# A layer with a selective scan: transform products dealt out anew over TensorE's units, and the threshold search written out with a table of bits

## The chip, the cores and the metric

The kernel runs on one NeuronCore of one Trainium2 chip. The metric is the device time of one execution in microseconds (us), as the median of the runs shown. The names of the engines are TensorE (PE; its weight loads are PEld), VectorE (DVE), ScalarE (ACT), GpSimd (POOL) and SyncE (SP, which issues most DMAs).

## The reference, cut to what matters

The input is 16 sequences of 256 tokens with 128 features, float32. Two layers follow each other. Layer 0 adds a bidirectional selective scan (with a Fourier branch) and a mixture of eight experts to its normalised input; layer 1 adds a delta-rule attention and a feed-forward part. The change touches the scan and the routing of layer 0 alone.

```
# scan part, for each of two directions, 256 channels x 16 states
x     = silu(causal_conv(x))
delta = softplus(dt @ dtproj + bias);  dA = exp(delta * A);  dBu = delta * B * x
h     = dA * h + dBu                   # over 256 tokens
y     = sum over the 16 states of h * C, + D * x,  times silu(z)
# Fourier branch, added to y
xf = fftn(x);  xc = silu(conv5(concat(xf.real, xf.imag)) + bias)
v  = abs(ifftn(complex(xc)) * max(silu(z)));  out_f = (v - mean(v)) / sqrt(var(v) + 1e-5)
# routing of the experts
w, idx = softmax(top2(x @ Wr + br));   each expert keeps its 640 largest w
```

## The kernel before, in words

The program runs stage by stage, with all engines meeting between two stages: `norm_input`, `moe_route`, `moe_experts`, `mamba_fft` (the scan stage), `moe_combine`, `layer1`. No stage reaches into the next, so a time won in one moves all that follows it.

**`moe_route`.** For each expert VectorE finds the threshold that 640 weights reach, two bits of the float at a time, in 15 steps. A step makes three candidates from the threshold and `bits[:, 0]` (L995), compares all weights with them (L996), counts (L998), has TensorE add the counts over the partitions (L910, matmul into `psC`), turns the sums into masks with `bits[:, 1]` (L1000, L1001), sets the bits (L1003, three instructions) and shifts `bits` right by two (L1004). The steps are a hardware loop. `link` lets each VectorE instruction wait for the one before. Between the sums TensorE works on `fold` (L905, eight instructions, the folded weights of the Fourier convolution): from step 5 on one `fold` stands behind each sum, and the next sum waits in TensorE's queue behind it. ScalarE evicts each fold (L932). GpSimd clears `zeros`, `ones` and `bits` at the start (L938 to L942); SyncE waits for these before it issues the store of zeros and the loads of the next stages' weights. The last sum (L916) and what follows have no fold behind them.

**`mamba_fft`.** A turn handles two sequences; there are 8 turns (the first and the last are written out, six are a hardware loop). A turn has 16 units: direction r = unit // 8, a group of 4 states, a half c of the channels. For unit `un`:

- ScalarE: `decays(e)` (L500, two per unit, two instructions each) writes exp(delta*A) into `dA`, one of two buffers, so `decays(e)` waits for the scan two back.
- VectorE: two scans (L721), then `drive(un + 1)` (L714, the next unit's inputs), and in odd places `halve` (L727, adds halves of an even unit's result so that TensorE has 2 rather than 4 products).
- GpSimd: `weigh` (L402, two instructions of 128x1024) multiplies by `crow` once `drive` or `halve` has been done. At four units of a turn it also fetches expert outputs (L408 to L412), at four others it weighs and stores them (L418 to L422).
- TensorE in unit s: `total(un = s - 2)` (L651; L644 at un 0, 1, 8, 9) sums the states into `psY`; the jobs of `JOB_AT` (L601: projections for the next scans, through the single buffer `psG`); and `FFT_STEPS[s]` products of the Fourier branch (L617, L619, through the single buffer `psF`).
- The Fourier branch has 14 stages: two forward transforms (2 products each), four convolutions (10 each), four inverse transforms of one axis (4 each), four of the other axis (4 of half size each); 76 products. ScalarE evicts each stage (L506, L511 with L514, a SiLU over all, after the last convolution, L517, L519) at a place in its queue that `ends` works out from `FFT_STEPS`. Between convolutions and inverse transforms VectorE has `fold(i)` (L756 to L760), after the scans of unit `FOLD`.
- The end of a pair of sequences lies in the next turn's units 1 to 3 (`END_DVE`): `y` from `psY` (L733), `V` (L735), then, after ScalarE's square root (L526), the variance (L738 to L743), after the next root (L530) the scaling (L746 to L750).

`evict` of the jobs `DE` (L474 to L481) makes delta, which the scans of the other direction need. Where ScalarE changes between exp, SiLU, logarithm and root, a table load (ACT_TABLE_LOAD) stands in its queue.

## Time and profile before

| | |
|---|---|
| time, median of 3 runs | 2558.19 us (2556.44 to 2562.94) |
| profiled execution | 2562.55 us, its span 2560.8 us |
| busy: PE, DVE, ACT, POOL | 2005.1, 1924.6, 1153.2, 1048.3 us |
| scans of the scan stage | 373.8 to 1628.8 us |
| threshold search | 53.5 to 131.6 us |

Times in the rows are from the start of the span. A row of the timeline has its start, its length, the engine, the line, what is written and read, how many instructions were merged into it, and in brackets how long the engine had been idle and who ended that.

### The profile page before, as it was taken

The page shows a single profiled execution, that of the slowest core. Times are in us where ns is not written, and L with a number is a line of the kernel's source. Part 1 is how long each engine was busy: PE and PEld are TensorE (multiplying, and loading weights), DVE is VectorE, ACT ScalarE, POOL GpSimd, SP SyncE. Part 2 cuts the span into 40 slices and gives each one's busy share as a digit, 9 for nine tenths or more (in the row PEclk, how much of TensorE's full clock was granted, in tenths as well). Part 3 has the DMA queues.
Part 4 walks back from the last instruction along what each step waited for, and adds up shares of the span by engine and source line. Part 5 has one row for each costly group of instructions (what it writes and reads, how often), then busy time and mean ns, then how long its engine had stood idle before and what let it go on. Part 6 is the DMA issues. An engine that isn't in the chain of part 4 may idle for free. (4 is left out here: it accounts for less than half of the span.)

```text
span 2560.8 us, 27131 instructions
## 1 busy us (share of the span) xinstructions
PE 2005.1 (78%) x8841; PEld 1222.3 (48%) x8841; DVE 1924.6 (75%) x1922; ACT 1153.2 (45%) x1989; POOL 1048.3 (41%) x680
## 2 busy tenths in 40 slices
PE   3611959989899898997989988502899999999996
PEld 3300823334333343343433433201688887887886
DVE  5720037998989989898998989667678777877866
ACT  2000445655556555565565654233334434443432
POOL 0045006656756567566675666401122113113121
PEclk9955979999999999999999999755899999999998
DMA  7001322333323333233322423062000000000000
GB/s 275 9 18 53 113 105 94 126 113 127 122 96 136 105 132 117 99 141 113 127 104 102 148 110 112 25 175 74 13 1 22 20 0 20 20 0 20 16 3 15
DMA packets 110373, 206.44 MB, mean 81 GB/s; under 512 B 10504, under 2 KB 87491, under 8 KB 93296
## 3 DMA queue, kind: packets, MB, share of 16 engines
q1 hardware_dynamic: 104432, 196.16, 21.9%
q0 software_dynamic: 5888, 9.61, 1.9%
q8 instruction: 29, 0.48, 0.1%
q14 instruction: 24, 0.20, 0.0%
HBM read 181.98 MB, written 27.26 MB: 82 GB/s over the span
## 5 line engine op out<-in xcount | busy, mean ns | idle before, releaser
L402 POOL TENSOR_TENSOR m_h<-m_h,m_crow 128x1024 f32<-128x1024 f32 x256 | 596.0, 2350 | 441.2 <-DVE m_h L714 291.1
L721 DVE TENSOR_TENSOR_SCAN m_h<-m_dA,m_h 128x1024 f32<-128x1024 f32 x256 | 571.7, 2275 | 59.3 <-ACT m_dA L500 54.6
L651 PE MATMUL m_psY<-m_h,mc_ident 128*128 128x512 f32 x768 | 369.8, 619 | 59.6 <-DVE m_h L727 55.2
L500 ACT ACTIVATE m_dA<-m_delta,m_negA 128x510 f32<-128x510 f32 x512 | 325.7, 678 | 141.0 <-DVE m_h L721 139.7
L714 DVE TENSOR_TENSOR m_h<-m_brow,m_dx 128x2048 f32<-128x2048 f32 x128 | 339.8, 2655 | 7.5 <-PE m_psY L651 7.1
L617 PE MATMUL m_psF<-m_G,mc_wf 128*128 128x512 f32 x640 | 298.1, 613 | 6.2 <-ACT m_Z L511 6.2
L651 PEld LDWEIGHTS m_psY<-m_h,mc_ident 128*128 128x128 f32 x768 | 149.1, 197 | 246.0 <-issue 170.6
L1541 PE MATMUL a_bank<-a_XT,a_M 128*128 128x128 f32 (+1 forms) x1536 | 199.1, 273 | 35.3 <-DVE a_XT L1884 34.5
L617 PEld LDWEIGHTS m_psF<-m_G,mc_wf 128*128 128x128 f32 x640 | 122.2, 195 | 177.8 <-issue 165.0
L1541 PEld LDWEIGHTS a_bank<-a_XT,a_M 128*128 128x128 f32 (+1 forms) x1536 | 173.4, 183 | 55.3 <-DVE a_XT L1884 50.7
L1541 PE MATMUL a_bank<-a_QT,a_X 128*128 128x128 f32 (+1 forms) x1536 | 174.3, 267 | 0.0
L1741 ACT ACTIVATE a_QT<-a_bank 128x256 f32<-128x256 f32 x192 | 74.3, 387 | 214.5 <-PE a_bank L1541 214.5
L1541 PEld LDWEIGHTS a_bank<-a_QT,a_X 128*128 128x128 f32 (+1 forms) x1536 | 165.5, 183 | 3.2 <-ACT a_QT L1741 3.2
L1505 POOL TENSOR_TENSOR a_bd<-a_fm,lc_masks 128x1024 f32<-128x1024 f32 x32 | 76.3, 2411 | 158.2 <-ACT a_fm L1741 158.2
L1884 DVE COPY_PREDICATED a_XT<-lc_levels,a_bank 128x256 f32<-128x256 int32 x192 | 96.8, 537 | 57.2 <-DVEq L1882 20.6
L601 PE MATMUL m_psG<-m_xnp,mc_wk 128*128 128x512 f32 x256 | 125.5, 635 | 12.5 <-DMA m_xnp<-xnT_scratch 9.0
L1511 POOL TENSOR_TENSOR a_xres<-a_xres,lc_lng 128x512 f32<-128x512 f32 x8 | 10.2, 1271 | 292.7 <-DVE a_xres L1948 292.7
L952 POOL DMA_INDIRECT slots_scratch<-r_xbuf,r_ibuf x64 | 62.6, 979 | 137.4 <-issue 134.6
L617 PE MATMUL m_psF<-mc_dft,m_ZF 128*128 128x512 f32 x256 | 118.3, 605 | 0.3 <-DVE m_ZF L760 0.3
L601 PE MATMUL m_psG<-m_u,mc_xp 128*64 128x512 f32 (+1 forms) x128 | 74.0, 708 | 49.8 <-ACT m_dt L465 49.0
L412 POOL DMA_INDIRECT m_chosen<-rows_scratch,m_index x64 | 81.1, 1268 | 35.8 <-POOLq L410 26.1
L601 PEld LDWEIGHTS m_psG<-m_xnp,mc_wk 128*128 128x128 f32 x256 | 52.5, 209 | 87.3 <-issue 75.3
(326 smaller groups left out, 3354.7 us busy)
## 6 DMA issues: line engine op xcount, KB each, us to landing
m_brow<-bc_scratch SPq DMA_DIRECT2D x64, 1024.0 KB, 4.8
m_crow<-bc_scratch SPq DMA_DIRECT2D x64, 1024.0 KB, 4.7
cr_convw<-in_convw SPq DMA_DIRECT2D x1, 5120.0 KB, 23.1
e_w<-in_w SPq DMA_DIRECT2D x16, 256.0 KB, 2.9
slots_scratch<-r_zeros SPq DMA_DIRECT2D x1, 2560.0 KB, 10.0
e_xs<-slots_scratch SPq DMA_DIRECT2D x8, 320.0 KB, 5.1
rows_scratch<-e_ys POOLq DMA_DIRECT2D x8, 320.0 KB, 4.4
xrows<-in_x SPq DMA_DIRECT2D x4, 512.0 KB, 5.3
```

What stands on the lines that cost most here:

```text
L402: pool.tensor_tensor(hs, hs, crow[:, g % 2, 2 * k:2 * k + 2, :], ALU.mult).then_inc(hc_done, 1)
L412: pool.indirect_dma_start(chosen[:, k, :], None, rows_dram, bass.IndirectOffsetOnAxis(ap=index[:, k, :], axis=0)).then_inc(gathered, 16)
L500: ins = act.activation(dA[:, e % 2, n, :, 1:], dr, ACT.Exp, scale=negA[:, r, k:k + 1])
L601: mm = pe.matmul(out, lhsT=lhsT, rhs=rhs, start=start, stop=stop)
L617: mm = pe.matmul(psF[:], lhsT=lhsT, rhs=rhs, start=n == 0, stop=n == len(mms) - 1)
L651: mm = pe.matmul(psY[:, c, :], lhsT=ident[:], rhs=turned(h[:, un % NB, n, :]), start=False, stop=un >= 14 and n == last - 1)
L714: dve.tensor_tensor(h[:, un % NB], brow[:, g % 2], dx[:, r, c, :].unsqueeze(1).broadcast_to([P, 4, ROW]), ALU.mult).then_inc(dbu_done, 1)
L721: dve.tensor_tensor_scan(hq, dA[:, k].rearrange("p n s l -> p (n s l)"), hq, 0.0, ALU.mult, ALU.add).then_inc(scan_done, 1)
L1505: ins = pool.tensor_tensor(bd[:, ck, s], rows, own, ALU.mult)
L1541: return pe.matmul(out, lhsT=lhsT, rhs=rhs, start=start, stop=stop, **kw)
L1741: return act.activation(out, in_, ACT.Copy)
L1884: return dve.copy_predicated(cols_h(T, 1 << k, t), mask.bitcast(I32), source)
```

## The change

Four things. `FFT_STEPS` has other numbers with the same sum, 76, so that each unit of a turn has about the same number of products; the places of ScalarE's evictions follow from it. `FOLD` goes from 8 to 10. The first part of `finish` (`y` and `V`) becomes `take`, which stands at the end of unit 1, behind `drive(2)` and `halve(0)`, not ahead of them. And the threshold search is written out: `bits` holds the masks of all 15 steps (made by GpSimd at the start, 90 memsets in place of 6), the shift and the loop go.

```diff
--- before.py
+++ after.py
@@ -202,7 +202,7 @@
     ROW = 2 * L
     UNITS, NB = 16, 4
 
-    FFT_STEPS = [4, 3, 7, 7, 7, 6, 6, 4, 0, 4, 4, 4, 4, 6, 6, 4]
+    FFT_STEPS = [4, 3, 3, 4, 8, 4, 7, 6, 5, 0, 0, 6, 8, 8, 5, 5]
     PRE = (0, 2, 4, 6, 8, 10, 12, 14)
     with ExitStack() as ctx:
         sb, ps, sem = makers(nc, ctx, "m")
@@ -281,7 +281,7 @@
                 e = int(np.searchsorted(limits, n))
                 ends[j] = e + 1 - (limits[e] - n) / FFT_STEPS[e]
         assert max(ends.values()) <= UNITS
-        PARTS1, PARTS0, MAXZ, FOLD = 5, 14, 9, 8
+        PARTS1, PARTS0, MAXZ, FOLD = 5, 14, 9, 10
         END_ACT, END_DVE = (2.05, 3.05), (1, 2, 3)
 
         with nc.Block() as block:
@@ -726,13 +726,15 @@
                     hs = h[:, un % NB]
                     dve.tensor_tensor(hs[:, 0:2, :], hs[:, 0:2, :], hs[:, 2:4, :], ALU.add).then_inc(pre_done, 1)
 
-                def finish(i, s):
+                def take(i, s):
                     if s == END_DVE[0]:
                         wait(sum_done, i * UNITS + UNITS)
                         wait(job_ready, seq(i, OUT) + 1)
                         dve.tensor_tensor(y[:], psY[:], sz[:], ALU.mult).then_inc(y_taken, 1)
                         wait(fft_evicted, i * FJOBS + FJOBS)
                         dve.tensor_tensor(V[:], Z[:, :, 0, :], Z[:, :, 1, :], ALU.add).then_inc(z_taken, 1)
+
+                def finish(i, s):
                     if s == END_DVE[1]:
                         dve.wait_ge(mod_ready, i + 1)
                         link(dve.tensor_reduce(stat[:, 2, :], V[:], AX.X, ALU.add))
@@ -785,6 +787,8 @@
                             halve(i, s - 1)
                         if s == 0 and has_last and UNITS - 1 in PRE:
                             halve(i - 1, UNITS - 1)
+                        if has_last:
+                            take(i - 1, s)
                     dve.sem_clear(dve_step)
                     done[0] = 0
 
@@ -805,6 +809,7 @@
                 if UNITS - 1 in PRE:
                     halve(NPAIR - 1, UNITS - 1)
                 for s in END_DVE:
+                    take(NPAIR - 1, s)
                     finish(NPAIR - 1, s)
 
 
@@ -836,7 +841,8 @@
         pos = sb("pos", [P, 2, NT], I32)
         m, w = sb("m", [P, 3, NT]), sb("w", [P, 3, NT])
         kept, dest = sb("kept", [P, 2, NT]), sb("dest", [P, 2, NT])
-        bits = sb("bits", [P, 2, 3, NE], I32)
+        STEPS = 15
+        bits = sb("bits", [P, STEPS, 2, 3, NE], I32)
         thr, cand, acc = sb("thr", [P, NE], I32), sb("cand", [P, 3, NE], I32), sb("acc", [P, 3, NE], I32)
         t3, cnt3 = sb("t3", [P, 3, NT, NE]), sb("cnt3", [P, 3, NE])
         cnt, need, first = sb("cnt", [P, NE]), sb("need", [P, NE]), sb("first", [P, NE])
@@ -937,9 +943,10 @@
                     pool.sem_clear(semaphore)
                 pool.memset(zeros[:], 0.0).then_inc(const_ready, 1)
                 pool.memset(ones[:], 1.0).then_inc(const_ready, 1)
-                for k, (added, step) in enumerate(((1, 1), (2, 3), (3, 1))):
-                    pool.memset(bits[:, 0, k, :], added << 28)
-                    ins = pool.memset(bits[:, 1, k, :], step << 28)
+                for i in range(STEPS):
+                    for k, (added, step) in enumerate(((1, 1), (2, 3), (3, 1))):
+                        pool.memset(bits[:, i, 0, k, :], added << 28 - 2 * i)
+                        ins = pool.memset(bits[:, i, 1, k, :], step << 28 - 2 * i)
                 ins.then_inc(const_ready, 1)
                 pool.wait_ge(slots_zeroed, 16)
                 with pool.Fori(0, NT // (2 * G)) as i:
@@ -990,20 +997,17 @@
 
                 dve.wait_ge(const_ready, 3)
                 dve.sem_clear(step_done)
-                with dve.Fori(0, 15) as i:
-                    done[0] = 0
-                    link(dve.tensor_tensor(cand[:], thr[:].unsqueeze(1).broadcast_to([P, 3, NE]), bits[:, 0], ALU.bitwise_or))
+                done[0] = 0
+                for i in range(STEPS):
+                    link(dve.tensor_tensor(cand[:], thr[:].unsqueeze(1).broadcast_to([P, 3, NE]), bits[:, i, 0], ALU.bitwise_or))
                     link(dve.tensor_tensor(t3[:], key[:].unsqueeze(1).broadcast_to([P, 3, NT, NE]),
                                            cand[:].bitcast(F32).unsqueeze(2).broadcast_to([P, 3, NT, NE]), ALU.is_ge))
                     dve.tensor_reduce(cnt3[:], t3[:].rearrange("p k n e -> p k e n"), AX.X, ALU.add).then_inc(count_ready, 1)
                     dve.wait_ge(count_summed, i + 1)
                     link(dve.tensor_scalar(acc[:], psC[:], float(CAP), -1.0, ALU.is_ge, ALU.mult))
-                    link(dve.tensor_tensor(acc[:], acc[:], bits[:, 1], ALU.bitwise_and))
+                    link(dve.tensor_tensor(acc[:], acc[:], bits[:, i, 1], ALU.bitwise_and))
                     for k in range(3):
                         link(dve.tensor_tensor(thr[:], thr[:], acc[:, k, :], ALU.bitwise_xor))
-                    link(dve.tensor_scalar(bits[:], bits[:], 2, None, ALU.logical_shift_right))
-                    dve.sem_clear(step_done)
-                done[0] = 0
                 thrf = over_n(thr[:].bitcast(F32))
                 link(dve.tensor_tensor(gt[:], key[:], thrf, ALU.is_gt))
                 dve.tensor_reduce(cnt[:], by_e(gt[:]), AX.X, ALU.add).then_inc(count_ready, 1)
```

On VectorE in unit 1 of a turn in the loop, before (the scans read SCALAR_TENSOR_TENSOR here; L714 is `drive`, L727 `halve`):

```order
L721 SCALAR_TENSOR_TENSOR m_h<-m_dA,m_h 128x1024
L719 REGISTER_ALU
L721 SCALAR_TENSOR_TENSOR m_h<-m_dA,m_h 128x1024
L291 ISA x2
L733 TENSOR_TENSOR m_y<-m_psY,m_sz 128x1024
L291 ISA
L735 TENSOR_TENSOR m_V<-m_Z 128x1024
L291 REGISTER_ALU
L711 ISA
L714 TENSOR_TENSOR m_h<-m_brow,m_dx 128x2048
L727 TENSOR_TENSOR m_h<-m_h 128x1024
```

and now:

```order
L721 SCALAR_TENSOR_TENSOR m_h<-m_dA,m_h 128x1024
L719 REGISTER_ALU
L721 SCALAR_TENSOR_TENSOR m_h<-m_dA,m_h 128x1024
L291 REGISTER_ALU
L711 ISA
L714 TENSOR_TENSOR m_h<-m_brow,m_dx 128x2048
L727 TENSOR_TENSOR m_h<-m_h 128x1024
L291 ISA x2
L733 TENSOR_TENSOR m_y<-m_psY,m_sz 128x1024
L291 ISA
L735 TENSOR_TENSOR m_V<-m_Z 128x1024
```

`y` and `V` have moved behind `drive(2)` and `halve(0)`.

On ScalarE in units 2 and 3 of the same turn, before (L468 evicts a projection, L511 the first convolution, L530 is the root for the variance, L500 the decays of unit 4, L474 the first part of delta):

```order
L468 ACTIVATE m_bc<-m_psG 32x512
L504 REGISTER_ALU
L511 ACTIVATE m_Z<-m_psF,mc_small 128x512
L530 ACT_TABLE_LOAD
L530 ACTIVATE m_stat<-m_stat 128x4
L494 REGISTER_ALU
L500 ACT_TABLE_LOAD
L500 ACTIVATE m_dA<-m_delta,m_negA 128x2x255 x2
L494 REGISTER_ALU
L500 ACTIVATE m_dA<-m_delta,m_negA 128x2x255 x2
```

and now:

```order
L468 ACTIVATE m_bc<-m_psG 32x512
L530 ACT_TABLE_LOAD
L530 ACTIVATE m_stat<-m_stat 128x4
L494 REGISTER_ALU
L500 ACT_TABLE_LOAD
L500 ACTIVATE m_dA<-m_delta,m_negA 128x2x255 x2
L494 REGISTER_ALU
L500 ACTIVATE m_dA<-m_delta,m_negA 128x2x255 x2
L451 REGISTER_ALU
L474 ACTIVATE m_tmp<-m_psG,mc_small 128x512
```

The eviction of the first convolution no longer stands ahead of the root; it has moved behind delta.

On ScalarE around the SiLU over all four convolutions (L514), before:

```order
L451 REGISTER_ALU
L486 ACT_TABLE_LOAD
L486 ACTIVATE m_sz<-m_psG 128x512
L504 REGISTER_ALU
L511 ACTIVATE m_Z<-m_psF,mc_small 128x512
L514 ACTIVATE m_Z<-m_Z 128x2048
L494 REGISTER_ALU
L500 ACT_TABLE_LOAD
L500 ACTIVATE m_dA<-m_delta,m_negA 128x2x255 x2
L494 REGISTER_ALU
L500 ACTIVATE m_dA<-m_delta,m_negA 128x2x255 x2
```

and now:

```order
L463 ACT_TABLE_LOAD
L463 ACTIVATE m_u<-m_psG,mc_small 128x512
L504 REGISTER_ALU
L511 ACTIVATE m_Z<-m_psF,mc_small 128x512
L514 ACTIVATE m_Z<-m_Z 128x2048
L494 REGISTER_ALU
L500 ACT_TABLE_LOAD
L500 ACTIVATE m_dA<-m_delta,m_negA 128x2x255 x2
L494 REGISTER_ALU
L500 ACTIVATE m_dA<-m_delta,m_negA 128x2x255 x2
```

The last convolution and the SiLU now stand one unit later: ahead of them is the SiLU of the next pair's projection (L463), and the decays right behind them are those of unit 10, where they were those of unit 9.

## Rows read from the trace of the kernel before

**Rows 1.** Waits of VectorE, 539 to 1494 us: total, times, longest.
```profile
DVE m_h L721 <- ACT m_dA L500: 39.9, 14, 4.5
DVE m_ZF L756 <- ACT m_Z L514: 21.7, 6, 4.0
DVE m_y L733 <- PE m_psY L651: 20.1, 7, 3.3
DVE m_stat L746 <- ACT m_stat L530: 11.2, 6, 1.9
```

**Rows 2.** Busy time by stretch, six turns: engines, granted clock, DMA share.
```profile
859.00:1017.00 158.00, 138.75 (x334) 60.10 (x333) 144.17 (x80) 92.92 (x127) 100.23 (x58) 0.97 0.35 118
...
sum 955.00, PE 841.54 PEld 362.72 DVE 858.11 ACT 556.22 POOL 604.22; mean PE 140.26 PEld 60.45 DVE 143.02 ACT 92.70 POOL 100.70
```

**Rows 3.** Timeline of VectorE, parts of one turn and of the first.
```profile
842.79 4.46 DVE L721 TENSOR_TENSOR_SCAN m_h<-m_dA,m_h 128x1024 f32<-128x1024 f32 x2
...
859.21 1.23 DVE L733 TENSOR_TENSOR m_y<-m_psY,m_sz 128x1024 f32<-128x1024 f32 x1 [3.32 <-PE m_psY L651]
...
863.68 1.22 DVE L727 TENSOR_TENSOR m_h<-m_h 128x1024 f32<-128x1024 f32 x1
...
898.69 4.47 DVE L721 TENSOR_TENSOR_SCAN m_h<-m_dA,m_h 128x1024 f32<-128x1024 f32 x2 [2.46 <-ACT m_dA L500]
...
934.84 1.22 DVE L756 TENSOR_TENSOR m_ZF<-m_Z 128x1016 f32<-128x1016 f32 x1 [2.76 <-ACT m_Z L514]
...
409.14 2.29 DVE L714 TENSOR_TENSOR m_h<-m_brow,m_dx 128x2048 f32<-128x2048 f32 x1 [7.12 <-PE m_psY L651]
```

**Rows 4.** Timeline of VectorE and GpSimd where both read the same memory.
```profile
983.53 4.66 POOL L402 TENSOR_TENSOR m_h<-m_h,m_crow 128x1024 f32<-128x1024 f32 x2
...
985.65 3.62 DVE L703 TENSOR_TENSOR m_delta<-m_delta,m_dx 128x1024 f32<-128x1024 f32 x1
```

**Rows 5.** Timeline of TensorE in that turn.
```profile
855.48 3.60 PE L651 MATMUL m_psY<-m_h,mc_ident 128*128 128x512 f32 x8
...
871.18 2.75 PE L601 MATMUL m_psG<-m_u,mc_xp 128*32 128x512 f32 x4 [4.23 <-ACT m_dt L465]
...
919.10 5.31 PE L617 MATMUL m_psF<-m_G,mc_wf 128*128 128x512 f32 x12
924.25 3.60 PE L651 MATMUL m_psY<-m_h,mc_ident 128*128 128x512 f32 x8
```

**Rows 6.** Timeline of ScalarE in that turn.
```profile
880.98 0.69 ACT L511 ACTIVATE m_Z<-m_psF,mc_small 128x512 f32<-128x512 f32 x1 [6.34 <-PE m_psF L617]
...
932.90 1.91 ACT L514 ACTIVATE m_Z<-m_Z 128x2048 f32<-128x2048 f32 x1
934.83 1.28 ACT L500 ACT_TABLE_LOAD   x1
936.12 2.52 ACT L500 ACTIVATE m_dA<-m_delta,m_negA 128x510 f32<-128x510 f32 x4
```

**Rows 7.** Waits of VectorE in the search, 53 to 132 us.
```profile
DVE r_cand L995 <- DVE r_bits L1004: 9.6, 14, 0.8
```

**Rows 8.** Timeline of one search step, of the folds, and of GpSimd's masks.
```profile
125.66 0.57 DVE L1003 TENSOR_TENSOR r_thr<-r_thr,r_acc 128x8 int32<-128x8 int32 x3
126.27 0.19 DVE L1004 TENSOR_SCALAR r_bits<-r_bits 128x48 int32<-128x48 int32 x1
127.14 0.18 DVE L995 TENSOR_TENSOR r_cand<-r_thr,r_bits 128x24 int32<-128x24 int32 x1 [0.68 <-DVE r_bits L1004]
...
83.66 5.35 PE L905 MATMUL r_psW<-cr_convw,r_spec 128*128 128x512 f32 x8
...
125.03 3.68 PE L905 MATMUL r_psW<-cr_convw,r_spec 128*128 128x512 f32 x8
...
34.89 0.10 POOL L941 MEMSET r_bits<- 128x8 int32 x1
...
35.07 0.10 POOL L942 MEMSET r_bits<- 128x8 int32 x1
```

## The prediction

> **What bounds the kernel now.** I read the waits of VectorE first, then the busy times by stretch, then the timelines of one turn engine by engine. The six turns of the loop take 955 us, 159.2 each; in them VectorE is busy 143.0 and TensorE 140.3 of a turn [rows 2]. VectorE has nothing to do for 16.2 us a turn, and 93 of the 97 us come under four names: scans that wait for `decays`, the folding of Z that waits for ScalarE's SiLU, `y` that waits for TensorE's sums, and the reciprocal that waits for the root [rows 1]. So VectorE sets the pace, and it loses a tenth to three engines that come late. Behind ScalarE's lateness is TensorE: ScalarE sat 6.34 us for the first convolution, with the root and the decays of unit 4 in its queue behind it [rows 6]. TensorE gives a product of 512 columns every 0.86 us (919.10 to 924.25 for six) [rows 5].
>
> In the search VectorE waits for nothing but its own chain: after the shift it takes 0.68 us to the next candidate, 9.6 us in 14 steps [rows 7].
>
> **The search.** From the end of L1003 (125.66 + 0.57 = 126.23) to the next L995 (127.14) are 0.91 us: a hand-over, the shift of 0.19, and the loop's end [rows 8]. Written out, one hand-over of 0.04 stays (126.23 to 126.27), so 0.87 falls away, 14 times: 12.2 us. The loop's entry gives some 0.5 more. Against it stands TensorE. A step goes from about 5.15 to 4.28 us, and a fold (3.68 us) and a sum must fit in. Warm they do, by some 0.3 us. The first fold takes 5.35 [rows 8]; a sum would stand 1.2 us behind it. The last fold stands ahead of L916 as before, so the last step's gain is not had. Search: 12.2 + 0.5 - 1.2 = 11.5 us less. Masks: GpSimd makes six in 0.18 us, one each 0.036 [rows 8], so 84 more take 3.0 us; SyncE issues the store of zeros and the loads 3 us later, hidden since the first to need them, step 4's spectrum, comes near 74 us and the loads land near 69. If each took its full 0.10 it would be 8.7 us and the cover nearly gone, 2 us late at worst.
>
> **The scan stage: the ledger.** In products of 512 columns (half-size ones as halves, the output job as 2), TensorE has in units 0 to 15: before 10, 11, 14, 14, 9, 12, 9, 9, 6, 12, 11, 10, 7, 7, 5, 6; now 10, 11, 10, 11, 10, 10, 10, 11, 11, 8, 7, 12, 11, 9, 4.5, 6.5. The sum, 152 or 131 us, stays. No table load is added in a turn of the loop. Follow one turn from its first scan (842.79, time 0) [rows 3].
>
> *Unit 1.* `y` comes at 16.4, since TensorE ends the sums then [rows 3, 5]. Before, VectorE stood 3.3 us. Now `drive(2)` (2.2) and `halve(0)` (1.1) fill that, `y` and `V` (2.3) follow, and the scans of unit 2 begin at 18.8 where they began at 22.0. Gain 3.2. The price is nothing if GpSimd leaves `V` alone (below).
>
> *Unit 3.* The root is ahead of the first convolution in ScalarE's queue, so the 1.9 us of its wait go. The scans of unit 4 begin near 42, not 46.4.
>
> *Unit 5.* Its decays stand behind delta, delta behind the two `DE` jobs, and those behind three products in place of seven: 3.4 us earlier. Now the first convolution's eviction (0.7) stands between delta and the decays. The scans begin near 52, not at 55.9; VectorE still waits some 3 us there, as the 2.46 before [rows 3].
>
> *Units 6 to 9.* With 10 to 11 products TensorE keeps up with the decays; the wait at unit 7 (up to 4.5 [rows 1]) and the one for Z at unit 8 (up to 4.0 [rows 1]) go. VectorE would be ready for unit 10 near 94, before it began at 106.3.
>
> *Unit 10.* Here it is given back in part. TensorE ends the first convolution near 47; to the end of the last it has 52 products, 44.8 us, and some 2 us of waits for evictions: 93.8. Behind that in ScalarE's queue stand the eviction 0.7, SiLU 1.9, table load 1.28 and two decays 1.3 [rows 6]: the scans of unit 10 cannot begin before 99. A new wait of 5 us, but 7.2 us earlier than before. Folding (2.5) now comes after it, so unit 11 is 5.1 us earlier.
>
> *Units 11 to 15.* The third and fourth inverse transforms' evictions stand behind delta in ScalarE's queue; TensorE waits 4 us there, and the scans of unit 14 some 2 us for decays behind it. In exchange GpSimd is done when the inputs of unit 14 come, which in this turn cost 3.62 rather than 1.2 [rows 4]. The turn ends at about 152.3 where it ended at 158.4. TensorE no longer sits 6.6 us before the next turn, which is where its clock fell (granted 0.97 in the mean [rows 2]), so the turns that had longer stalls (160) gain more: I take 152.6 against the mean of 159.2, 6.6 a turn, 40 us for six. The first turn has a wait of 7.12 for TensorE behind seven products that become three [rows 3]: 5 us. The last has no jobs for a next pair, so TensorE is not late at unit 10, but two more table loads: 6 us. Scan stage: 51 us less. The walk's hand-overs are rounded; 2 us a turn of error is 16.
>
> **The sum.** 2562.6 of the profiled execution, less 11.5 and 51, is 2500.1. That execution was 4.4 above the median, so 2496.
>
> **Two rules against rows.** VectorE's L703 was issued at 985.65 and took 3.62 us, 2.4 more than its usual, exactly to the end of GpSimd's two products (983.53 + 4.66) and its own 1.2 [rows 4]. The Trainium skill, SBUF — State Buffer (SBUF: two separate sides), says that a VectorE instruction with two SBUF inputs and a GpSimd instruction shut each other out for the whole instruction; the row agrees. By it `y` (one input in PSUM) is free and `V` is not: the second rival is priced on that mechanism. ScalarE's exp begins at 936.12, right at the end of its table load (934.83 + 1.28 = 936.11) [rows 6]. The Trainium skill, ScalarE: Activation LUTs (What ACT_TABLE_LOAD costs), adds a drain of 1.38 us to each load; with it the wait at unit 10 would grow by 1.4, 10 us over the turns, and the sum be 2506. The row shows no such drain, and I go by the row.
>
> **The rivals.**
> *TensorE becomes the bound* (2515 to 2545). From unit 3 to 8 it has no slack in my walk, and a product at half clock costs 0.86 more. After an idle 4.23 us, four instructions took 2.75 where others took 1.9 [rows 5]. If such falls, or waits for the single buffers, cost it 4 us more before unit 10, the scans there begin at 103 and the turn gains 2.5: 20 us in all, 2527. For: the even ledger leaves it no light unit before 9. Against: most of its waits before were for ScalarE, which is earlier now.
> *`V` is shut out.* `halve(0)` now frees GpSimd before `V` is issued. If its two products (4.66) start ahead of `V`, the scans of unit 2 begin near 22.4, and the 3.2 us of seven turns are lost: 2518. Against: in unit 0's queue GpSimd has the index copy and two fetches between, which end near 18.6.
> *Slower.* The chain at unit 10, last convolution, SiLU, table, decays, decides alone from a TensorE that is 7 us later there than I have it (101, not 94): the scans of unit 10 come no sooner than before, the folding and the evictions behind delta then stand on top, 2.5 us and more a turn. At 10 us late the turn is 3 us longer than before, 24 in all less the search's 11.5: 2570. It needs TensorE at half clock for over ten products.
> *More than forecast.* The wait at unit 10 shrinks where ScalarE has its eviction in time: 3 us more a turn, 2472.
>
> **Chances.** The walk as it stands, 2480 to 2513: 0.52. The bound or the lock, 2513 to 2545: 0.26. More, below 2480: 0.10. Near nothing, 2545 to 2566: 0.06. Slower: 0.06. A measurement of this kernel tells 0.3% from no change, 7.7 us, so faster means below 2550.5: 0.88; same 0.06; slower 0.06. The range leaves a tenth on either side: 2474 to 2536; the likeliest alone has 2480 to 2513.
>
> **What will show it.** Right: search steps of some 4.3 us, no wait of L995; `y` without a wait and unit 2's scans 18.8 us into a turn; no wait of the reciprocal; a single wait of about 5 us at unit 10, for `decays`, behind L514; turns of 151 to 154 us. Wrong: a wait of `V`'s engine between L733 and the next scan; waits of over 7 us at unit 10, with TensorE's waits gone; more stretched L714 (over 3 us) as GpSimd falls behind a faster VectorE; a sum in the search that waits for a fold at every step.

## The result: 2534.7 us, and the profile after

The kernel after takes 2534.72 us (median of 4 runs, 2530.61 to 2537.48) where the one before takes 2559.93 beside it (4 runs, 2556.44 to 2562.94). The ratio is 0.9901, with a 95% interval of 0.9881 to 0.9921: 25 us less, where 62 were forecast. That lies just inside the prediction's wide range (2474 to 2536) and outside its likeliest (2480 to 2513). The profiled executions differ by 28.6 us (2562.55 and 2533.99). The scans of the scan stage begin 15.3 us earlier (358.5 for 373.8), the first turn is 0.6 shorter, the six turns of the loop together 7.1, the last 4.2; 1.4 lie elsewhere. Of the 15.3, the search itself is 12.7; where the scans begin also differs from execution to execution (354.2 to 361.6 in the profiles of the other kernels with the written-out search, which have the same code up to there). So the search gave what it should and the loop hardly anything.

The search in the kernel after: VectorE's waits, then one step of its timeline (L1002 is the first instruction of a step now, it was L995).

```profile
DVE r_acc L1007 <- PE r_psC L916: 8.6, 15, 0.8
...
102.38 0.18 DVE L1007 TENSOR_SCALAR r_acc<-r_psC 128x24 int32<-128x24 f32 x1 [0.49 <-PE r_psC L916]
...
102.82 0.57 DVE L1010 TENSOR_TENSOR r_thr<-r_thr,r_acc 128x8 int32<-128x8 int32 x3
103.42 0.18 DVE L1002 TENSOR_TENSOR r_cand<-r_thr,r_bits 128x24 int32<-128x24 int32 x1
103.64 0.96 DVE L1003 TENSOR_TENSOR r_t<-r_key,r_cand 128x768 f32<-128x768 f32 x1
104.63 1.53 DVE L1005 TENSOR_REDUCE r_cnt<-r_t 128x24 f32<-128x768 f32 x1
106.66 0.18 DVE L1007 TENSOR_SCALAR r_acc<-r_psC 128x24 int32<-128x24 f32 x1 [0.49 <-PE r_psC L916]
```

The wait of [rows 7] is gone. From L1007 to L1007 the step shown takes 4.28 us, and the candidate starts 0.03 us behind the third L1010, where 0.91 us lay between before [rows 8]. (In the first five steps, which have no fold, a step takes 4.48.)

VectorE's waits in the six turns (524.5 to 1472 us, y to y), and the busy time of two of the turns with the means of all six: PE, PEld, DVE, ACT and POOL busy, granted clock, DMA share and GB/s, as in [rows 2].

```profile
DVE m_h L721 <- ACT m_dA L500: 72.2, 18, 5.2
DVE m_stat L740 <- ACT m_V L526: 0.3, 1, 0.3
```

```profile
684.00:839.00 155.00, 137.93 (x334) 59.21 (x333) 144.77 (x80) 93.29 (x127) 108.49 (x58) 0.99 0.34 121
...
1312.00:1472.00 160.00, 142.00 (x333) 60.09 (x332) 144.43 (x80) 93.10 (x127) 107.77 (x58) 0.96 0.33 117
sum 948.00, PE 844.96 PEld 360.11 DVE 867.95 ACT 558.94 POOL 648.79; mean PE 140.83 PEld 60.02 DVE 144.66 ACT 93.16 POOL 108.13
```

Of the four waits of [rows 1], three have gone, and the fourth, for `decays`, has grown from 39.9 to 72.2 us; it comes three times in every turn. The idle time is 13.3 us a turn where it was 16.2, and VectorE is busy 1.6 us more. A turn is 157.9 us (scan to scan), before 159.1. One turn of VectorE, from its first scan at 980.72, answers to [rows 3]:

```profile
997.35 1.21 DVE L733 TENSOR_TENSOR m_y<-m_psY,m_sz 128x1024 f32<-128x1024 f32 x1
998.49 1.21 DVE L735 TENSOR_TENSOR m_V<-m_Z 128x1024 f32<-128x1024 f32 x1
999.62 4.46 DVE L721 TENSOR_TENSOR_SCAN m_h<-m_dA,m_h 128x1024 f32<-128x1024 f32 x2
...
1034.08 4.47 DVE L721 TENSOR_TENSOR_SCAN m_h<-m_dA,m_h 128x1024 f32<-128x1024 f32 x2 [4.37 <-ACT m_dA L500]
...
1064.12 5.33 DVE L714 TENSOR_TENSOR m_h<-m_brow,m_dx 128x2048 f32<-128x2048 f32 x1
...
1082.66 4.47 DVE L721 TENSOR_TENSOR_SCAN m_h<-m_dA,m_h 128x1024 f32<-128x1024 f32 x2 [3.64 <-ACT m_dA L500]
...
1120.76 4.47 DVE L721 TENSOR_TENSOR_SCAN m_h<-m_dA,m_h 128x1024 f32<-128x1024 f32 x2 [3.79 <-ACT m_dA L500]
```

`y` doesn't wait, `V` isn't shut out, and unit 2's scans stand at 18.9. The three waits are at units 5, 10 and 14 (means of the six turns 3.6, 4.3 and 4.1). Unit 10 begins at 101.9, where the walk had 99.1, and from there to this turn's end it is 55.7 us, where the walk had 53.2: half of the missing time lies ahead of unit 10 and half behind it. Three places of the same turn show where it is lost. The rows are of ScalarE, of TensorE, and of SyncE's queue with GpSimd:

```profile
1110.40 1.15 ACT L481 ACTIVATE m_delta<-m_tmp,m_one 128x1024 f32<-128x1024 f32 x1
1111.45 0.58 ACT L517 ACTIVATE m_U<-m_psF 128x512 f32<-128x512 f32 x1
1117.52 0.60 ACT L517 ACTIVATE m_U<-m_psF 128x512 f32<-128x512 f32 x1 [5.49 <-PE m_psF L617]
1118.13 1.28 ACT L500 ACT_TABLE_LOAD   x1
1119.42 2.52 ACT L500 ACTIVATE m_dA<-m_delta,m_negA 128x510 f32<-128x510 f32 x4
```

```profile
1008.43 3.62 PE L601 MATMUL m_psG<-m_u,mc_xp 128*32 128x512 f32 x4 [3.71 <-ACT m_dt L465]
...
1069.35 3.71 PE L601 MATMUL m_psG<-m_xnp,mc_wk 128*128 128x512 f32 x8 [0.23 <-DMA m_xnp<-xnT_scratch]
...
1106.69 1.98 PE L617 MATMUL m_psF<-mc_dft,m_ZF 128*128 128x512 f32 x4
1112.08 5.40 PE L617 MATMUL m_psF<-mc_dft,m_ZF 128*128 128x512 f32 x8 [3.41 <-ACT m_U L517]
```

```profile
1061.41 1.28 POOL L386 TENSOR_TENSOR m_xtok<-m_xtok,m_outs 128x512 f32<-128x512 f32 x1
...
1062.87 0.40 SPq L339 DMA_DIRECT2D xa_scratch<-m_xtok  x1
1065.32 0.39 SPq L341 DMA_DIRECT2D m_xtok<-in_x  x1
1065.96 0.38 SPq L322 DMA_DIRECT2D m_xnp<-xnT_scratch  x1
```

First, at unit 12: the second inverse transform is through at 1108.6 (1106.69 + 1.98), but its eviction at 1111.45 stands behind delta. TensorE waits 3.41 us; the next products take 5.40 us for x8, where x4 had taken 1.98. The eviction after those, at 1117.52, stands ahead of the table load and the decays for which VectorE waits. Second, at unit 3: after 3.71 us of idleness the `BC1` job takes 3.62 us where the same job took 1.90 in another turn. Third, at unit 9: `DW0a` needs `xnp`, and SyncE issues its load (L322) only after the store and the reload of `xtok` (L339, L341), which wait for GpSimd's residual (L386). That stands in GpSimd's queue behind `weigh` and the expert products of unit 6. `drive(9)`, issued at 1064.12 beside GpSimd's next products (1062.63 to 1067.28), takes 5.33 for 2.3. TensorE's wait for this load is small here, 3.1 us over the six turns.

### The profile page after: what moved, and what is told of

Same layout as the page of the kernel before. It is cut to its first block and busy times, and to the rows that moved or that the text cites. A ratio compares the mean times of both kernels' runs of the same rounds, so it can differ in the third digit from the quotient of the medians.

```text
span 2532.3 us, 27126 instructions
## 1 busy us (share of the span) xinstructions
PE 2001.6 (79%) x8841; PEld 1214.0 (48%) x8841; DVE 1936.0 (76%) x1907; ACT 1157.9 (46%) x1991; POOL 1105.8 (44%) x764
## 5 line engine op out<-in xcount | busy, mean ns | idle before, releaser
L714 DVE TENSOR_TENSOR m_h<-m_brow,m_dx 128x2048 f32<-128x2048 f32 x128 | 362.0, 2828 | 4.1 <-PE m_psY L651 3.7
L500 ACT ACTIVATE m_dA<-m_delta,m_negA 128x510 f32<-128x510 f32 x512 | 325.9, 677 | 76.7 <-DVE m_h L721 75.8
L651 PE MATMUL m_psY<-m_h,mc_ident 128*128 128x512 f32 x768 | 351.0, 593 | 4.7 <-POOL m_h L402 3.9
L617 PE MATMUL m_psF<-mc_dft,m_ZF 128*128 128x512 f32 x256 | 136.9, 673 | 40.2 <-ACT m_U L517 40.0
L601 PE MATMUL m_psG<-m_xnp,mc_wk 128*128 128x512 f32 x256 | 122.7, 623 | 15.5 <-DVE m_skip L801 9.0
L617 PEld LDWEIGHTS m_psF<-mc_dft,m_ZF 128*128 128x128 f32 x256 | 50.7, 211 | 123.2 <-issue 62.6
L601 PE MATMUL m_psG<-m_u,mc_xp 128*64 128x512 f32 (+1 forms) x128 | 69.8, 672 | 40.6 <-ACT m_dt L465 39.9
```

The source lines that it names most:

```text
L500: ins = act.activation(dA[:, e % 2, n, :, 1:], dr, ACT.Exp, scale=negA[:, r, k:k + 1])
L601: mm = pe.matmul(out, lhsT=lhsT, rhs=rhs, start=start, stop=stop)
L617: mm = pe.matmul(psF[:], lhsT=lhsT, rhs=rhs, start=n == 0, stop=n == len(mms) - 1)
L651: mm = pe.matmul(psY[:, c, :], lhsT=ident[:], rhs=turned(h[:, un % NB, n, :]), start=False, stop=un >= 14 and n == last - 1)
L714: dve.tensor_tensor(h[:, un % NB], brow[:, g % 2], dx[:, r, c, :].unsqueeze(1).broadcast_to([P, 4, ROW]), ALU.mult).then_inc(dbu_done, 1)
```

## The experiments

Times are medians beside the kernel before on the same chip, as its ratio with the 95% interval. "A turn" is the mean of the six turns of the loop in the profiled execution, scan to scan.

**The parts one at a time.** The search alone:

```diff
-                with dve.Fori(0, 15) as i:
+                for i in range(STEPS):
```

> Kernel before with the written-out search alone. The trace of after has the search 12.7 us shorter (77.1 to 64.4, first candidate to the last mask). Theory A (the parts are independent, the search's share is a plain sum): 12 to 14 us less than before, ratio 0.995, turns of the loop 159.1 as before. Rival (the later start of other work or a later load costs some of it): under 9 us less, or turns that differ from 159.1.

Measured: 2549.78 us, 0.9963 (0.9949 to 0.9977), 9.5 us less; turns 159.0. In its profile the scans start 13.1 us earlier. The median lies between theory A (12 to 14) and the rival (under 9), and the interval, 5.9 to 13.1 us, reaches into both; the turns are as before, which is against the rival.

`FFT_STEPS` and `FOLD` alone:

```diff
-    FFT_STEPS = [4, 3, 7, 7, 7, 6, 6, 4, 0, 4, 4, 4, 4, 6, 6, 4]
+    FFT_STEPS = [4, 3, 3, 4, 8, 4, 7, 6, 5, 0, 0, 6, 8, 8, 5, 5]
```

> Kernel before with the new FFT_STEPS and FOLD alone; y and V stay ahead of drive(2) and halve(0), the search stays a loop. Theory A (what unit 1 wins is taken back by the two waits at units 5 and 10, which stand at times set by TensorE and ScalarE, not by VectorE): y waits about 3.3 us again, but the waits at units 5 and 10 shrink by as much, so a turn is 157.5 to 158.5 and the time 5 to 12 us less than before. Rival B (each stall counts in full, as the prediction's walk had it for unit 1): a turn is 3 us longer than in the kernel after, 161, and the time 10 to 15 us more than before.

Measured: 2551.94, 0.9974 (0.9963 to 0.9985), 6.7 less; turns 158.6, waits at units 5, 10 and 14 of 1.6, 4.7 and 3.5, and `y` 3.2. Rival B falls. Theory A has the size right and one place wrong: beside the kernel after, the wait at unit 5 is shorter by 2.0 and the one at unit 14 by 0.6, but that at unit 10 is 0.4 longer.

`take` alone:

```diff
+                        if has_last:
+                            take(i - 1, s)
```

> Kernel before with take at the end of unit 1 alone; FFT_STEPS, FOLD and the search as before. Theory A (absorbed): the scans of unit 2 begin at 18.9 of a turn in place of 22.0, but unit 3's reciprocal and the decays of unit 5 wait for TensorE's convolution as before, so these waits grow by about 3 us together and a turn is 158.5 to 159.3: 0 to 5 us less than before. Rival B (counts in full): a turn 3 us shorter, 156, 18 to 22 us less.

Measured: 2550.21, 0.9966 (0.9953 to 0.9979), 8.7 less; turns 157.6. VectorE's waits in its six turns:

```profile
DVE m_h L721 <- ACT m_dA L500: 36.4, 14, 4.5
DVE m_stat L748 <- ACT m_stat L530: 21.5, 6, 4.0
DVE m_ZF L758 <- ACT m_Z L514: 19.1, 6, 4.0
```

The three ratios multiply to 0.9903; together they measured 0.9901, so in time no interaction shows beyond the noise, which is some 0.2%. In the turns of the loop one does: alone, `FFT_STEPS` with `FOLD` wins 0.5 us a turn and `take` 1.5, together 1.2. Set on top of `take`, the new `FFT_STEPS` and `FOLD` shorten no turn of the loop (157.6 before them, 157.9 with them); what they win is 0.7 us in the first turn and 3.2 in the last.

Each alone wins less in the loop than the stall that it takes away: of the 2.9 us at `y` in the mean (17.3 over the six), `take` alone keeps 1.5, since the reciprocal then waits 3.6 us for the root in place of 1.9 (21.5 and 11.2 over six). That lies between theory and rival. On top of `FFT_STEPS` `take` is worth 0.7 a turn (158.6 to 157.9): of the 3.2 at `y`, the wait at unit 5 took 2.0 (1.6 to 3.6) and the one at 14 took 0.6.

**The eviction ahead of delta.**

```diff
-        (np.ceil(ends[j]) - 0.05 - (np.ceil(ends[j]) - ends[j]) / 5, "fft", j)
+        (12.61 if j == S3 + 1 else np.ceil(ends[j]) - 0.05 - (np.ceil(ends[j]) - ends[j]) / 5, "fft", j)
```

> Kernel after with one eviction moved: the second inverse transform's (L517, stage S3+1) stands ahead of delta (L474 to L481) in ScalarE's queue, not behind it. Theory A (the order of ScalarE's queue at units 12 to 14 is what ate a part of the gain): TensorE's wait of 3.4 us at L617/L517 falls under 1, the products behind it run at full clock, the wait of VectorE at unit 14 (2.1 to 5.2, mean 4.1) falls by 3 or more, and a turn is 154 to 155.5: 15 to 25 us less than the kernel after, 2510 to 2520. Rival B (TensorE's throughput is the bound, the waits only move): the wait at unit 14 moves to another unit, a turn stays 157 to 158.5, and the time is within 6 us of the kernel after.

Measured: 2510.78, 0.9809 (0.9795 to 0.9824), 24 us less than the kernel after; turns 154.6, the first turn 1.9 shorter and the last 2.1. VectorE's waits in the six turns, and the same place of one turn on TensorE:

```profile
DVE m_h L721 <- ACT m_dA L500: 39.1, 12, 5.3
```

```profile
1097.29 1.98 PE L617 MATMUL m_psF<-mc_dft,m_ZF 128*128 128x512 f32 x4
1099.96 3.70 PE L617 MATMUL m_psF<-mc_dft,m_ZF 128*128 128x512 f32 x8 [0.69 <-ACT m_U L517]
1105.09 1.98 PE L617 MATMUL m_psF<-mc_dft,m_ZF 128*128 128x512 f32 x4 [1.42 <-ACT m_U L517]
```

TensorE's wait is 0.69 for 3.41 and the eight instructions take 3.70 for 5.40. The ledger per turn: the wait at unit 14 goes (4.1), the one at unit 5 shrinks from 3.6 to 2.0, that at unit 10 grows by 0.2, and unit 14 itself is 2.2 longer (11.4 for 9.2), since VectorE is back where GpSimd still works (L703 takes 3.46 us there and 1.20 in the kernel after). Sum 3.3, as the turns say. A place in a queue, with no product moved, gave as much as the whole change had given. The rival, throughput, falls for this place.

**The projection behind the last convolution**, on top of that:

```diff
-    JOB_AT = [0.3, 1.3, 2.3, 2.4, 3.3, 3.6, 5.4, 6.3, 7.3, 8.3, 9.3, 10.3, 10.4, 11.3, 12.3]
+    JOB_AT = [0.3, 1.3, 2.3, 2.4, 3.3, 3.6, 5.4, 6.3, 7.3, 9.1, 9.3, 10.3, 10.4, 11.3, 12.3]
```

> Kernel of e1_u1_ahead (2510.8, turns 154.6), and the first projection of the next pair (DW0a) stands behind the last convolution in the queues, not ahead of it. Theory A (the wait of 3.8 to 5.3 us at unit 10 is the chain DW0a, last convolution, SiLU, table load, decays): the convolution ends 3.6 us earlier, the SiLU of the projection with it leaves the front of ScalarE's queue, the wait at unit 10 falls to 0 to 1.5, and a turn is 151 to 152.5: 2490 to 2500. It may cost a table load more at unit 11. Rival B (TensorE's throughput): the wait goes to unit 11 or 12, the turn stays above 153.5, 2505 or more.

Measured: 2531.86, 0.9905 (0.9886 to 0.9923), 21 us more than its base; turns 158.1. The rival's numbers came, with another reason than it gave. TensorE in one turn:

```profile
1072.84 3.60 PE L601 MATMUL m_psG<-m_xnp,mc_wk 128*128 128x512 f32 x8
1079.41 5.40 PE L601 MATMUL m_psG<-m_xnp,mc_wk 128*128 128x512 f32 x8 [2.97 <-ACT m_u L463]
```

The wait at unit 10 did fall (4.5 to 1.4). But the two projections share the single `psG`, and between them stood, in ScalarE's queue, the convolution's eviction, the SiLU over all, the decays and three table loads. TensorE waited 2.97 us for that, at half clock behind it, and delta came late: waits of 3.2 at unit 11 and 5.7 at unit 14.

**The residual one unit earlier, and the load ahead of the store**, each on top of the moved eviction:

```diff
-                        if un == 6 and has_last:
+                        if un == 5 and has_last:
                             residual(i - 1, seq(i, OUT))
```

> Kernel of e1_u1_ahead, and GpSimd adds the residual (L386, 1.28 us) behind the products of unit 5, not of unit 6. Theory A (in unit 8 drive(9) takes 5.3 us in place of 2.3 because GpSimd comes late with the products of unit 7, by the residual): drive(9) falls to 2.3 to 4.1. Since VectorE has a wait of 3.8 to 5.3 at unit 10 right behind, which is set by TensorE and ScalarE, the gain is swallowed: the turn stays at 154.1 to 154.9 with a wait at unit 10 longer by what the drive gave. Rival C (VectorE's time counts in full): a turn 1.3 to 3 us shorter, 2492 to 2502.

```diff
+                    if has_next:
+                        sp.wait_ge(job_evicted, seq(i, GZ) + 2)
+                        normed(i + 1)
                     if has_last:
                         sp.wait_ge(res_ready, i)
                         ...
-                    if has_next:
-                        sp.wait_ge(job_evicted, seq(i, GZ) + 2)
-                        normed(i + 1)
```

> Kernel of e1_u1_ahead, and SyncE issues the load of the next pair's xnp (L322) ahead of the store and the load of xtok (L339, L341), which wait for GpSimd's residual. GpSimd's queue stays. Theory D (the 1.2 us a turn that e2_residual5 won came from this load: in the kernel after it is issued at 1065.96, 3.1 us behind the store, and TensorE waits for it at DW0a): drive(9) stays at 5.3, but the wait at unit 10 goes from 3.8 to 5.3 down to about 2 to 3, a turn is 153.2 to 153.7, 2502 to 2508. Rival C (the won time was VectorE's, by the shorter drives): the turn stays 154.6, 2509 to 2513.

Measured: the residual 2505.08, 0.9791 (0.9774 to 0.9809), turns 153.4; the load 2506.00, 0.9778 (0.9760 to 0.9796), turns 153.9. SyncE's queue in the latter:

```profile
1047.90 0.39 SPq L322 DMA_DIRECT2D m_xnp<-xnT_scratch  x1
1048.50 0.40 SPq L342 DMA_DIRECT2D xa_scratch<-m_xtok  x1
```

`drive(9)` stayed at 5.3 us with the load ahead and fell to 4.1 with the residual moved (while `drive(8)` rose from 2.5 to 3.4), yet both win nearly the same. TensorE's wait for the load, 4.6 us over six turns in the base, is gone in both. So the load's lateness, as theory D had it, is 0.7 of the 1.2 us a turn; the 0.5 between the two may be the drives', which wasn't told apart. (The ratios' intervals overlap here; it is the turns that tell the kernels apart.) The wait at unit 10 is 3.5 or 3.8 in every turn now, no longer 3.8 to 5.3; theory D had forecast 2 to 3.

**Less work for TensorE.** Two of the ten products of each convolution are left out, so the result is no longer the reference's. First in the kernel after, then with eviction and residual moved:

```diff
+                            if CV <= j < S3 and n in (4, 5):
+                                continue
```

> Kernel after with two of the ten products of each convolution left out (eight products of 0.43 to 0.86 us a turn; the sum over the two middle terms is missing). Theory A (TensorE is late at three places only, and each place has its own chain through ScalarE): the waits at units 5 and 10 fall by 1.7 and by 4 to 5, that at unit 14 stays since it comes from the eviction behind delta, a turn is 152 to 154. Rival B (throughput is the bound): the turn falls by the whole 3.4 to 6.9 us of products and the wait at unit 14 goes as well, 150 to 151.

Measured: 2527.12, 0.9880 (0.9859 to 0.9901); turns 157.7. Eight products less in a turn made the turns of the loop 0.2 us shorter. The first and the last turn, in which VectorE waits for nothing at unit 10 now, are 4.0 and 3.8 us shorter, and with them the whole kernel is 5 to 8 us faster. TensorE in one turn (L601 is the projection as before):

```profile
1065.75 6.58 PE L601 MATMUL m_psG<-m_xnp,mc_wk 128*128 128x512 f32 x8 [4.13 <-DMA m_xnp<-xnT_scratch]
1072.17 3.59 PE L619 MATMUL m_psF<-m_G,mc_wf 128*128 128x512 f32 x8
```

In the loop the time won was spent waiting for the load of `xnp` (27.9 us over six turns), and the job behind it took 6.58 us in place of 3.60. The wait at unit 10 rose to 6.2. Neither theory had that.

> Kernel of e2_residual5 (2505.1, turns 153.4) without two of the ten products of each convolution (the middle two terms missing). In e3_light the eight products less a turn made nothing faster: TensorE, earlier at DW0a, waited 4.1 us there for the load of xnp, and the products behind ran at half clock. With the load early and the eviction ahead of delta that should not be. Theory B (TensorE's throughput up to the last convolution sets the wait of 3.5 at unit 10): the wait goes, a turn is 149.5 to 150.5, 2478 to 2487. Rival (a further chain stands there): above 152.

Measured: 2467.92, 0.9645 (0.9628 to 0.9663); turns 148.9, of which VectorE is busy nearly all. Three turns of it:

```profile
sum 446.00, PE 397.97 PEld 169.80 DVE 440.07 ACT 279.25 POOL 336.11; mean PE 132.66 PEld 56.60 DVE 146.69 ACT 93.08 POOL 112.04
```

The same products left out now are worth 4.5 us a turn (153.4 to 148.9), more than expected, and unit 10 begins at 94.4: it was forecast that VectorE would be ready near 94. So the wait of 3.5 that is left at unit 10 in the full kernel is set by how many products TensorE has up to there.

**The lock.** A VectorE and a GpSimd instruction that shut each other out: the kernel after without GpSimd's two expert instructions (the fetched rows are then stored unweighted and unsummed), and the same with `V` made ahead of `y`:

```diff
-                    pool.tensor_tensor(chosen[:], chosen[:], gate[:, :, bass.ds(t, 1)].broadcast_to([P, 2, DM]), ALU.mult).then_inc(moe_step, 1)
...
-                    pool.tensor_tensor(chosen[:, 0, :], chosen[:, 0, :], chosen[:, 1, :], ALU.add).then_inc(moe_step, 1)
```

> Kernel after without GpSimd's two instructions L418 and L420 of the scan stage (1.6 and 1.3 us, four times a turn; the fetched rows are stored unweighted, so the gate's product and the sum of the two experts are left out). Theory A (the lock costs VectorE time only where no wait for another engine follows): the drives of units 8 and 12 fall from 5.3 and 4.1 to 2.3 to 2.7, but the waits at units 10 and 14 grow by what was won; the turn falls by 0 to 2 us from 157.9. Rival C (each stretched drive counts in full): 6 us a turn less, 2490.

Measured: 2530.05, 0.9886 (0.9867 to 0.9906). Four executions took 2528.57 to 2532.29, the fifth 2544.47, and that is the profiled one: its turns are 160.3, longer than with the work. What follows holds for it alone; how the turns of the other four, which are some 14 us faster, went isn't recorded. VectorE and GpSimd in one of them (L731 is `V` here, L729 `y`):

```profile
1162.11 1.22 DVE L729 TENSOR_TENSOR m_y<-m_psY,m_sz 128x1024 f32<-128x1024 f32 x1 [1.43 <-PE m_psY L647]
1163.25 5.36 DVE L731 TENSOR_TENSOR m_V<-m_Z 128x1024 f32<-128x1024 f32 x1
...
1162.86 4.66 POOL L402 TENSOR_TENSOR m_h<-m_h,m_crow 128x1024 f32<-128x1024 f32 x2
```

The drives are short now (2.7 for 5.3 and 4.1), and the waits at units 10 and 14 swallow that (5.8 and 6.9), as theory A had it. What nobody had: with GpSimd done sooner, its next products stand 0.4 us ahead of `V`, and `V` ends at 1168.61, 1.1 behind the second of them. So it is in all six turns. That is the prediction's second rival. The Trainium skill, SBUF — State Buffer (SBUF: two separate sides), says that such a pair excludes each other for a whole instruction. The row agrees in that `V` was held; it was held for two instructions, though, and not let in between them.

```diff
-                        wait(sum_done, i * UNITS + UNITS)
-                        wait(job_ready, seq(i, OUT) + 1)
-                        dve.tensor_tensor(y[:], psY[:], sz[:], ALU.mult).then_inc(y_taken, 1)
                         wait(fft_evicted, i * FJOBS + FJOBS)
                         dve.tensor_tensor(V[:], Z[:, :, 0, :], Z[:, :, 1, :], ALU.add).then_inc(z_taken, 1)
+                        wait(sum_done, i * UNITS + UNITS)
+                        wait(job_ready, seq(i, OUT) + 1)
+                        dve.tensor_tensor(y[:], psY[:], sz[:], ALU.mult).then_inc(y_taken, 1)
```

> Kernel of e3_nomul (turns 160.4; gate's product and sum of the experts left out), and V is made ahead of y. In e3_nomul V was issued 0.4 us behind GpSimd's two products and took 5.4 us, not 1.2. Theory (the lock on V costs the turn 4.2 us): V takes 1.2 to 1.3 while TensorE still sums, y is untouched by GpSimd since it reads psY, the scans of unit 2 begin 4 us earlier, a turn is 155.5 to 157. Rival (absorbed by the wait at unit 5): that wait grows from 2.6 to over 5 and a turn stays above 159.

Measured: 2524.62, 0.9859 (0.9844 to 0.9874); turns 157.4. `V` takes 1.21 us, the wait at unit 5 grows from 2.5 to 4.8. Between the two profiled executions 2.9 us of a turn are won back, less than the theory's 3.4 and more than the rival's. Between the medians it is only 5.4 us in all, under 1 us a turn, so this pair shows what the lock costs where it strikes and not how often it does. In the next pair profiles and medians agree.

**GpSimd's expert work elsewhere**, on top of `e4_load_first`, and then with `V` ahead of `y` too:

```diff
-                        if un % 4 == 0:
-                            experts_sum(i, un // 4)
-                        if un % 4 == 2:
-                            experts_weigh(i, un // 4)
+                        if un in (0, 3, 6, 9):
+                            experts_sum(i, un // 3)
+                        if un in (2, 5, 8, 11):
+                            experts_weigh(i, un // 3)
```

> Kernel of e4_load_first, and GpSimd's expert work stands at other units: fetches in units 0, 3, 6, 9 (were 0, 4, 8, 12), the two products in 2, 5, 8, 11 (were 2, 6, 10, 14). Theory (a lock ahead of a wait that another engine sets costs nothing, one behind it costs in full: units 14 and 0 have no such wait after them up to unit 5): the stretched drive of unit 0 (4.1) falls to 2.7, the long unit 15 (11.4) to about 10, and a turn is 0.5 to 2 us shorter than in e4_load_first. Rival: new collisions at units 7 to 10 push VectorE past the time at which unit 10 could start, and the turn is longer.

Measured: 2511.26, 0.9805 (0.9790 to 0.9821), 5 us more than its base; turns 155.1 in the mean, four of 156.6 or 156.7 and two of 152.2 and 151.5. The drive of unit 0 and unit 14 (called 15 in the expectation) did shorten (4.1 to 2.7, 11.4 to 9.6), while unit 13 grew from 8.2 to 10.1. The rival's collisions came too: `drive(8)` and `drive(9)` take 4.6 and 5.9 us (2.5 and 5.4 in the base), and the wait at unit 10 shrinks from 3.8 to 0.4. In the four long turns `V` was shut out:

```profile
829.49 1.23 DVE L733 TENSOR_TENSOR m_y<-m_psY,m_sz 128x1024 f32<-128x1024 f32 x1 [1.02 <-PE m_psY L651]
830.63 5.75 DVE L735 TENSOR_TENSOR m_V<-m_Z 128x1024 f32<-128x1024 f32 x1
...
830.64 4.65 POOL L402 TENSOR_TENSOR m_h<-m_h,m_crow 128x1024 f32<-128x1024 f32 x2
```

> Kernel of e4_spread, and V is made ahead of y in take. In e4_spread four of six turns had V shut out for 4 us by GpSimd's products and lasted 156.6, the two others 151.5 and 152.2. Theory (the lock on V is what those four turns lost, in a kernel whose other waits are small): V takes 1.2 in every turn, a turn is 151 to 152.5, the time 2488 to 2497. Rival (what V lost there is absorbed by the wait at unit 5, which was 2 us shorter in those turns): a turn above 154, 2505 or more.

Measured: 2498.89, 0.9768 (0.9750 to 0.9787), the lowest of the kernels that compute everything, some 35 us below the kernel after, though its interval overlaps those of `e4_load_first` and `e2_residual5`. All six turns are 152.9 to 153.6, and the wait at unit 5 is 4.3 in the mean where it was 2.5. So the long turns lost 3.4 us to the lock and not the whole 5.6 by which unit 1 had grown: the rest came out of the wait at unit 5. The turns that had been short are 1.5 longer now, so the theory's 152.5 and 2497 were both too low; unit 10 begins at 100.8, 1.2 later than in `e4_load_first`, with those collisions ahead of it.

## Why the prediction missed

The scan stage was forecast 51 us shorter (loop 40, first turn 5, last 6) and is 12 us shorter (7.1, 0.6, 4.2). The loop is where it failed, at units 10 and 14. Both steps took TensorE's products at full clock and left out what its pause at unit 12 costs behind it.

**The search: right.** 11.5 forecast, 12.7 in the trace (77.1 to 64.4 us), 9.5 (5.9 to 13.1) by itself. TensorE's sums wait for no fold. That includes the first, which took 3.70 us and not the 5.35 that the sum went by, so the 1.2 us taken off for it were not due.

**Units 1 to 4: right.** Scans of unit 2 at 18.8 forecast, 18.9 measured; of unit 4 near 42, 41.9 (1022.67). The reciprocal's wait, the one at unit 7 and the one for Z went as foreseen.

**Unit 5: nearly.** Forecast 3, measured 3.6, and 2.5 to 4.4 from turn to turn. What varies is TensorE's clock, as TensorE's rows of two turns show:

```profile
694.74 1.90 PE L601 MATMUL m_psG<-m_u,mc_xp 128*32 128x512 f32 x4 [3.70 <-ACT m_dt L465]
...
849.54 3.15 PE L601 MATMUL m_psG<-m_u,mc_xp 128*32 128x512 f32 x4 [3.70 <-ACT m_dt L465]
```

```profile
850.00:855.00 5.00, 5.00 (x9) 1.50 (x8) 4.84 (x4) 2.15 (x4) 1.85 (x1) 0.66 0.36 98
...
695.00:700.00 5.00, 5.00 (x12) 1.84 (x11) 4.84 (x4) 3.19 (x4) 1.81 (x1) 1.00 0.50 154
```

The same job after the same 3.70 us of idleness: the clock stayed full (2.4 GHz, 1.00) in one turn, whose wait at unit 5 was 2.45, and fell to half (1.2 GHz, 0.66 in the mean of the stretch) for a time in the other, whose wait was 3.96. The walk went by the full clock.

**Unit 10: the step that failed ahead of it.** "TensorE ends the first convolution near 47; to the end of the last it has 52 products, 44.8 us, and some 2 us of waits for evictions: 93.8." Measured 96.6 (the last convolution's eviction begins at 1077.39, 0.69 long, and TensorE had ended just before), and the scans began at 101.9, not 99.1. The chain behind the last convolution took 5.3 us, as forecast; what failed is when TensorE gets there. In the turn shown TensorE ends the first convolution near 49, and needs 47.6 us from there, 0.8 more than forecast. The larger part comes over from the turn before, from TensorE's pause at unit 12 (see unit 14): TensorE starts a turn's first projection 4.2 to 4.5 us after the first scan, and with that eviction moved 2.1 or 2.2 (2.8 in the first of the six). Unit 10 then begins at 100.4 in the mean, not 101.9. Half clock in the `BC1` job is of little account there: with the eviction moved it takes 3.0 to 3.6 us in every turn, and the first convolution's eviction still begins at 47.5 to 47.8, where it had begun at 48.1 to 50.0. The rest is the load: SyncE's queue was not walked, so nobody asked when `xnp` arrives for `DW0a`. In the turn shown TensorE waits only 0.2 us for it, so it looked harmless; but it was the next limit, 0.7 us a turn, and in `e3_light` TensorE waited 4.7 us a turn for it. With the residual moved as well the scans of unit 10 begin at 99.2 of a turn, where the walk had them.

**Unit 14: the step that failed behind it.** "The third and fourth inverse transforms' evictions stand behind delta in ScalarE's queue; TensorE waits 4 us there, and the scans of unit 14 some 2 us for decays behind it." The place and TensorE's wait (3.41) were seen, and it is the second transform's eviction that stood there. The price was mis-sized: 2 us holds at full clock only. Two turns show it, on TensorE and on VectorE:

```profile
797.30 3.70 PE L617 MATMUL m_psF<-mc_dft,m_ZF 128*128 128x512 f32 x8 [3.41 <-ACT m_U L517]
...
953.14 6.74 PE L617 MATMUL m_psF<-mc_dft,m_ZF 128*128 128x512 f32 x8 [3.41 <-ACT m_U L517]
...
963.16 4.47 DVE L721 TENSOR_TENSOR_SCAN m_h<-m_dA,m_h 128x1024 f32<-128x1024 f32 x2 [5.14 <-ACT m_dA L500]
```

In the first of them the clock stayed full behind the pause, and VectorE waited 2.09 us at unit 14, just as forecast. In the other it waited 5.14. In all five turns but that one the same eight instructions took 5.40 to 6.76 us, the wait was longer by as much (3.8 to 5.15), and the mean is 4.1. It passes on to VectorE since the next eviction, behind these products, stands ahead of the decays. Moving that one eviction won 3.3 us a turn and 24 us in all. The forecast had also counted the idle 6.6 us ahead of a turn as where the clock fell; that pause is gone, but the clock fell behind those of 3.4 and 3.7 us instead (granted 0.96 to 0.99 in the six turns).

**First and last turn.** 5 and 6 us forecast, 0.6 and 4.2 measured. The first turn did win at unit 3 (11.5 for 14.9) and lost it in the same wait at unit 14, 4.2 us; with the eviction moved it is 1.9 us shorter.

**The rivals.** The time, 2534.7, is inside the first rival's 2515 to 2545, but its name, TensorE as the bound, holds in part, and that its range has the time is partly luck: it had the scans of unit 10 at 103 and 2.5 us a turn gained, where 101.9 and 1.2 were measured. Half clock and single buffers were its stated cause and were there, while `e1_u1_ahead` shows that most was the order of a queue. With that and the load mended the turn is 153.4, where the walk had 152.6, and only then is throughput what is left at unit 10 (`e4_light_all`). The second rival didn't happen here, by 0.8 us in the turn at 980.72: `V` ends at 999.70 and GpSimd's products begin at 1000.53; `V` takes 1.21 or 1.22 in every turn. Priced at 3.2 a turn, it cost 3.4 in each turn that it struck in `e4_spread`. Stretched drives, named as a sign of error, did come (5.33), but ahead of a wait set by others they cost next to nothing. What stays open is why the clock falls in one turn and not in the next, and how the last 0.5 us of the residual's gain divide.

## What to carry to other kernels

When a walk through queues finds that an engine will pause behind something long, price the pause with the products behind it at the slow clock as well as at the full one, and follow the next instruction of the same queue to whoever waits for it; then try the one-place move in the queue before counting the gain. Follow a late engine over the end of the turn, too: what it loses at the end of one turn it brings into the next. Work that an engine no longer has to wait for is only won if the next limit is further off: walk every queue up to that place, that of the loads too, and ask for each wait what would end last if it were gone. Stalls ahead of a wait that others set are free to take away and bring nothing; those behind the last such wait count in full.

## What was unexpected of the hardware

A VectorE instruction with both inputs in SBUF that was issued 0.4 us behind the first of two back-to-back products of GpSimd was held until both had ended: 5.36 us for one of 1.21. It wasn't let in between them.

In the turns of the loop TensorE with less to do was no faster: with eight products less it waited 4.13 us for a load and then ran a job of 3.60 us in 6.58, and the turn was 157.7 in the mean where it had been 157.9.

A pause of TensorE costs more than its length, and not always the same: behind the same 3.41 us of idleness the same eight instructions took 3.70 us in one turn and 5.40 to 6.76 in the five others (granted clock 1.00 in that one, 0.68 behind a pause that gave 5.40, 0.52 behind the one that gave 6.74). What decides it, no run here shows.
